# Maxima as extra rows of the stacked q: one product per key tile instead of two

### What is the reference?

```python
q, k, v = (qkv[0], qkv[1], qkv[2])
attn = jax.nn.softmax(jnp.einsum('bhnd,bhmd->bhnm', q, k) * scale, axis=-1)
o = jnp.einsum('bhnm,bhmd->bhnd', attn, v)
```

### What does the change do?

The unused 32 rows of the stack become part of the products. The k side (index 1) holds the selector there: GpSimd clears these rows for the whole stack and sets the ones, once, in place of `msel`. The q side (index 0) gets the rows of the maxima: VectorE copies the transposed rows from PSUM to `mrows`, as before but on partitions 96 to 127, and then copies them to four heads of the stack with a broadcast. `keys` is then one product of 128 rows per head. The order in `ticks` is changed as well. Left out below are only names of semaphores.

```diff
--- before.py
+++ after.py
@@ -295,7 +295,6 @@
         wproj_next, wfc2_next = carve(2, D), carve(2, D)
         vecs = carve(8)
         bias = carve(8)
-        msel = carve(HG, P, dt=BF16)
         L1W, L1B, L2W, L2B, PB, F2B, F1B = 0, 1, 2, 3, 4, 5, 6
         QB, KB, VB, HB, OB, FB = 0, 1, 2, 3, 5, 6
         Q_TERMS = (0, 0, 0, 1, 1, 2)
...
@@ -338,18 +337,26 @@
         def ticks(prep, tail, old, cur=True, fold=False, sq=False):
 
 
+            if cur:
+                yield "scores", 0, 0, 1
+            if tail:
+                yield "values", -1, 2, 0
+                yield "mrow", -1, 3, 0
+            if cur:
+                yield "max", 0, 0, 0
+            if prep:
+                yield "p_var", 1, 0, 0
             if tail:
                 yield "keys", -1, 3, 0
             if cur:
                 yield "mrow", 0, 0, 0
-            if prep:
-                yield "p_var", 1, 0, 0
             if old:
                 yield "t_fc2", -2, 0, 0
+            if tail:
+                yield "norm", -1, 2, 0
             if cur:
                 yield "scores", 0, 1, 0
             if tail:
-                yield "norm", -1, 2, 0
                 yield "keys", -1, 3, 1
             if prep:
                 yield "p_qk", 1, 0, 0
...
@@ -358,16 +365,13 @@
                 yield "max", 0, 1, 0
             if prep:
                 yield "p_res", 1, 0, 0
-            if cur:
-                yield "keys", 0, 0, 0
-            if sq:
-                yield "p_sq", 2, 0, 0
+            if fold:
+                yield "fold", 0, 0, 0
             if tail:
                 yield "values", -1, 3, 0
-            if fold:
-                yield "fold", 0, 0, 0
             if cur:
                 yield "mrow", 0, 1, 0
+                yield "keys", 0, 0, 0
                 yield "keys", 0, 0, 1
                 yield "scores", 0, 2, 0
             if tail:
...
@@ -378,39 +382,38 @@
                 yield "max", 0, 2, 0
             if tail:
                 yield "t_proj", -1, 0, 0
+            if cur:
+                yield "scores", 0, 3, 0
+                yield "values", 0, 0, 0
+            if sq:
+                yield "p_sq", 2, 0, 0
+            if cur:
+                yield "mrow", 0, 2, 0
+            if tail:
                 yield "t_sq", -1, 0, 0
             if cur:
-                yield "scores", 0, 3, 0
                 yield "keys", 0, 1, 1
-                yield "mrow", 0, 2, 0
-                yield "values", 0, 0, 0
+                yield "scores", 0, 3, 1
                 yield "norm", 0, 0, 0
-                yield "scores", 0, 3, 1
-                yield "keys", 0, 2, 0
             if prep:
                 yield "p_v", 1, 0, 0
+            if cur:
+                yield "keys", 0, 2, 0
+                yield "max", 0, 3, 0
             if tail:
                 yield "t_var", -1, 0, 0
             if cur:
-                yield "max", 0, 3, 0
+                yield "values", 0, 1, 0
             if tail:
                 yield "t_rstd", -1, 0, 0
             if cur:
                 yield "keys", 0, 2, 1
-                yield "values", 0, 1, 0
             if prep:
                 yield "scores", 1, 0, 0
             if cur:
                 yield "norm", 0, 1, 0
-                yield "mrow", 0, 3, 0
             if tail:
                 yield "t_fc1", -1, 0, 0
-            if prep:
-                yield "scores", 1, 0, 1
-            if cur:
-                yield "values", 0, 2, 0
-            if prep:
-                yield "max", 1, 0, 0
 
         def layers(eng, prefetch, fold_prep, fold_tail, rnd, chain_only, run=lambda u, steps: None):
 
...
@@ -424,7 +427,7 @@
             fold_prep(0, None)
             fold_tail(0, None)
             chain_only(first)
-            run(first, (("p_sq", 1, 0, 0), ("scores", 0, 0, 0), ("scores", 0, 0, 1), ("max", 0, 0, 0)))
+            run(first, (("p_sq", 1, 0, 0), ("scores", 0, 0, 0)))
             rnd(first, prep=True, tail=False, old=False, sq=True)
             rnd(second, prep=True, tail=True, old=False, sq=True)
             with eng.Fori(0, DEPTH - 1) as L:
...
@@ -520,13 +523,15 @@
             def _(pool):
                 credit(pool, "p_mid p_lo")
                 pool.memset(vaug, 1.0).then_inc(s_ones, 1)
-                pool.memset(msel, 0.0).then_inc(s_sel, 1)
-                pool.wait_ge(s_sel, 1)
+                pool.wait_ge(s_ones, 1)
+                pool.memset(stack[KROWS:P].rearrange("p a h s n -> p (a h s n)"), 0.0).then_inc(s_sel, 1)
                 for part in range(3):
-                    pool.affine_select(out=msel, in_=msel, compare_op=ALU.not_equal, fill=1.0,
-                                       base=-HG * part, pattern=[[-1, HG], [0, P]],
-                                       channel_multiplier=1).then_inc(s_sel, 1)
-                    pool.wait_ge(s_sel, part + 2)
+                    for b in range(2):
+                        for g in range(2):
+                            pool.wait_ge(s_sel, 4 * part + 2 * b + g + 1)
+                            sel = stack[KROWS:P, b, HG * g:HG * g + HG, 1]
+                            pool.affine_select(out=sel, in_=sel, compare_op=ALU.not_equal, fill=1.0, base=-HG * part,
+                                               pattern=[[-1, HG], [0, T2]], channel_multiplier=1).then_inc(s_sel, 1)
 
                 def split(u):
 
...
@@ -549,7 +554,7 @@
             def _(pe):
                 credit(pe, "p_vared p_qk_mm p_v_mm t_projected t_vared t_fc1 t_fc2 "
                            "a_scores a_mT a_keys a_pv")
-                pe.wait_ge(s_sel, 4)
+                pe.wait_ge(s_sel, 13)
                 pe.wait_ge(s_ones, 1)
                 pe.wait_ge(s_zero, 5)
 
...
@@ -644,9 +649,9 @@
                                 last.then_inc(sems["a_scores"], 1)
                     elif name == "mrow":
                         done(pe, "a_lo", u, i)
-                        done(pe, "a_mrows", u, i - 1)
+                        done(pe, "a_mcopied", u, i - 1)
                         for tt in range(2):
-                            last = pe.matmul(ps[0:32, 7, tt * P:tt * P + KT[tt]], mparts[0:KT[tt], ap, tt, :],
+                            last = pe.matmul(ps[KROWS:P, 7, tt * P:tt * P + KT[tt]], mparts[0:KT[tt], ap, tt, :],
                                              identb[0:KT[tt], 0:KT[tt]], start=True, stop=True)
                         last.then_inc(sems["a_mT"], 1)
                     elif name == "keys":
...
@@ -656,9 +661,8 @@
                             if hh % 2 == 0:
                                 done(pe, "a_exp", u, 2 * (2 * i + t - 1) + hh // 2)
                             o = ps[0:KT[t], 2 + hh // 2, (hh % 2) * NT:(hh % 2 + 1) * NT]
-                            pe.matmul(o, ks[:, HG * g + hh, b * NT + t * P:b * NT + t * P + KT[t]],
-                                      qs[:, HG * g + hh, b * NT:(b + 1) * NT], start=True, stop=False)
-                            last = pe.matmul(o, msel[:, hh, 0:KT[t]], mrows[:, ap, 0:NT], start=False, stop=True)
+                            last = pe.matmul(o, stack[:, par, HG * g + hh, 1, b * NT + t * P:b * NT + t * P + KT[t]],
+                                             stack[:, par, HG * g + hh, 0, b * NT:(b + 1) * NT], start=True, stop=True)
                             if hh % 2 == 1:
                                 last.then_inc(sems["a_keys"], 1)
                     elif name == "values":
...
@@ -862,8 +866,12 @@
                         dve.tensor_tensor(mp[:, :, 2 * HG:3 * HG], negres[:, ap], mp[:, :, HG:2 * HG], ALU.subtract).then_inc(sems["a_lo"], 1)
                     elif name == "mrow":
                         done(dve, "a_mT", u, i)
-                        done(dve, "a_keys", u, 2 * (2 * (i - 2) + 1) + 1)
-                        dve.tensor_copy(mrows[0:32, ap, 0:NT], ps[0:32, 7, 0:NT]).then_inc(sems["a_mrows"], 1)
+                        dve.tensor_copy(mrows[KROWS:P, ap, 0:NT], ps[KROWS:P, 7, 0:NT]).then_inc(sems["a_mcopied"], 1)
+                        done(dve, "a_keys", shift(u, -2), 15)
+                        done(dve, "a_mcopied", u, i)
+                        dve.tensor_copy(stack[KROWS:P, par, HG * g:HG * g + HG, 0, b * NT:(b + 1) * NT],
+                                        mrows[KROWS:P, ap, 0:NT].rearrange("p (a n) -> p a n", a=1).broadcast_to((P - KROWS, HG, NT))).then_inc(
+                                            sems["a_mrows"], 1)
                     elif name == "values":
                         done(dve, "a_pv", u, i)
                         done(dve, "a_logsum", u, i - 2)
```

More of the change, by code:

```diff
@@ L313, in early_fusion @@
             sem(n_)
-        for n_ in "a_scores a_max a_hi a_res a_mid a_lo a_mT a_mrows a_keys a_exp a_pv a_sums a_logsum a_rsum a_out".split():
+        for n_ in "a_scores a_max a_hi a_res a_mid a_lo a_mT a_mcopied a_mrows a_keys a_exp a_pv a_sums a_logsum a_rsum a_out".split():
             sem(n_)
@@ L775, in _ @@
             def _(dve):
```

(2 more changed lines are left out.)

### What did one profiled run look like?

The page is one execution under the profiler, slowest core; times in us unless marked ns, Lnnn a source line. Parts: engine busy times, 40 slices in busy tenths (PEclk is TensorE's granted clock), DMA queues, the critical chain, the costliest instruction groups (busy, mean ns, idle before and its releaser), DMA issues. The chain is left out here.

```text
span 5401.1 us, 106946 instructions
## 1 busy us (share of the span) xinstructions
PE 4734.3 (88%) x29773; PEld 2747.0 (51%) x29773; DVE 4210.1 (78%) x9915; ACT 3728.4 (69%) x6817; POOL 1800.1 (33%) x1049
## 2 busy tenths in 40 slices
PE   7988999989999989999899999587888788878876
PEld 2325666666666666666666665233333333333332
DVE  2017888878888778888788887299999999999997
ACT  4546777767777767777677777577676767667764
POOL 0001111101111011111111110377777777877775
PEclk9989999999999999999999999699999999999999
DMA  9974444424444334444244443277777777777775
GB/s 108 111 76 60 54 54 53 54 51 54 54 54 53 54 52 54 54 54 54 50 55 54 54 54 42 79 259 257 258 263 258 263 252 258 264 257 258 262 258 217
DMA packets 355956, 692.06 MB, mean 128 GB/s; under 512 B 44407, under 2 KB 290080, under 8 KB 355712
## 3 DMA queue, kind: packets, MB, share of 16 engines
q1 hardware_dynamic: 355712, 689.37, 54.2%
HBM read 523.03 MB, written 11.26 MB: 99 GB/s over the span
## 5 line engine op out<-in xcount | busy, mean ns | idle before, releaser
L1176 POOL TENSOR_TENSOR arena<-arena 128x916 f32<-128x916 f32 x512 | 1089.6, 2144 | 448.8 <-DMA arena<-rows_bc 386.9
L1505 DVE TENSOR_TENSOR_SCAN ps<-ps,arena 128x458 f32<-128x458 f32 x1024 | 1080.9, 1100 | 73.4 <-POOL arena L1176 57.1
L851 DVE TENSOR_REDUCE arena<-ps 128x2 f32<-128x394 f32 (+1 forms) x2048 | 1056.8, 556 | 60.0 <-PE ps L640 52.5
L746 ACT ACTIVATE arena<-ps 128x394 f32<-128x394 f32 (+1 forms) x2048 | 899.6, 491 | 117.4 <-PE ps L661 104.7
L1427 ACT ACTIVATE ps<-arena 128x456 f32<-128x456 f32 x1024 | 645.9, 643 | 477.3 <-DVE ps L1505 476.0
L536 POOL TENSOR_SCALAR arena<-arena 128x788 bf16<-128x788 f32 x128 | 108.5, 847 | 2601.1 <-DVE arena L826 2601.1
L659 PE MATMUL ps<-arena 96*128 96x197 bf16 (+1 forms) x4096 | 806.0, 252 | 46.0 <-DVE arena L866 35.7
L661 PE MATMUL ps<-arena 128*128 128x197 bf16 (+1 forms) x4096 | 801.6, 250 | 0.0
L1303 PE MATMUL ps<-arena,ident 128*128 128x458 f32 x1024 | 537.2, 608 | 249.1 <-DVE arena L1513 247.8
L1513 DVE TENSOR_TENSOR arena<-ps,arena 128x458 f32<-128x458 f32 x1024 | 589.9, 617 | 0.0
L640 PE MATMUL ps<-arena 96*128 96x197 bf16 (+1 forms) x4096 | 537.7, 252 | 7.7 <-DMA arena<-arena 5.9
(11 more groups left out here) (228 smaller groups left out, 7748.4 us busy)
## 6 DMA issues: line engine op xcount, KB each, us to landing
arena<-rows_bc SPq DMA_DIRECT2D x512, 916.0 KB, 4.7
arena<-arena SPq DMA_DIRECT2D x1536, 98.5 KB, 4.2
arena<-in_x SPq DMA_DIRECT2D x192, 196.0 KB, 18.9
out<-arena SPq DMA_DIRECT2D x32, 128.0 KB
rows_bc<-arena SPq DMA_DIRECT2D x64, 57.2 KB
out<-arena SPq DMA_DIRECT2D x32, 101.0 KB
arena<-in_txt SPq DMA_DIRECT2D x32, 32.0 KB, 4.1
arena<-in_L_tok_qkv_w SPq DMA_DIRECT2D x4, 192.0 KB
```

Of the source, the lines that this page charges most:

```text
L746: sc.activation(probs[0:KT[t], ap, t, 2 * j:2 * j + 2].rearrange("p b n -> p (b n)"), ps[0:KT[t], 2 + j, 0:2 * NT], ACT.Exp).then_inc(sems ...
L851: dve.tensor_reduce(negmax[0:KT[t], ap, t, 2 * j:2 * j + 2], ps[0:KT[t], j, 0:2 * NT].rearrange("p (b n) -> p b n", b=2), AX.X, ALU.max, n ...
L1176: pool.tensor_tensor(flat(inp[:, n % DEEP]), flat(du[:, par]), bcrep[:, n % RING, 0], ALU.mult).then_inc(sems["m_inp"], 1)
L1505: dve.tensor_tensor_scan(ps[:, 2 + k, 0:S2], ps[:, k, 0:S2], inp[:, n % DEEP, k], 0.0, ALU.mult, ALU.add).then_inc(sems["m_scan"], 1)
```

### How long did it take before?

| what | value |
|---|---|
| median of 3 runs | 5409.01 us (5408.01 to 5409.48) |
| the profiled execution | 5402.89 us, its span 5401.1 us |
| PE busy | 4734.3 us, 88% |
| DVE busy | 4210.1 us, 78% |
| ACT busy | 3728.4 us, 69% |
| POOL busy | 1800.1 us, 33% |
| L659 and L661, the two products of `keys` | x4096 each, mean 252 and 250 ns |
| L851, the maxima | x2048, mean 556 ns |
| L746, the exponential | x2048, mean 491 ns |

### Did it help?

Change in run time: +3.8%.

| what | before | after |
|---|---|---|
| median | 5409.24 us (5408.01 to 5417.79, 4 runs) | 5615.89 us (5596.5 to 5631.82, 4 runs) |
| ratio, 95% interval | 1 | 1.0377 (1.0342 to 1.0411) |
| span of the profiled execution | 5401.1 us | 5613.2 us |
| PE / DVE busy in the span | 4734.3 / 4210.1 us | 4616.2 / 4525.5 us |
| the addition after the projection (L838, L842 after): first of 128 | at 449.6 us | at 481.9 us |

The kernel became slower by 3.8%. The three stretches between those marks say where. Up to the first addition it is 32.3 us later; 8.8 us of that arise before the layers begin (GpSimd's first clearing starts at 383.74 us instead of 374.91), in a stage that the change does not touch. Between the first and the last addition lie 127 rounds: 2918.2 us before, 3098.0 us after, that is 22.98 and 24.39 us per round with the changes of layer in them, +179.8 us.

The account below looks back on a forecast made before the run. TensorE bounds the layers before, VectorE after, at 19.7 us plus 0.9 us of waits per round. 5409 − 243 (128 shorter rounds) + 30 (start of the layers) = 5196 us, 8 times in 10 between 5100 and 5330.

Parts of the forecast that it names:

- TensorE sets the pace, and 32 products taken out free 2.8 us of it per round: Layer rounds: TensorE, busy 937.64 of 1000 us, loses 32 overlapping second key products, about 2.8 us, needing about 18.3 us.
- A broadcast copy takes 0.45 us: VectorE's copy of 788 bf16 elements to four heads: 0.45 us, estimated between 0.35 and 0.60 us.
- Four copies add 1.8 us and VectorE needs 19.7 us: VectorE per round: 17.9 us before plus 1.8 us of copies, making it the busiest engine at 19.7 us.
- VectorE's waits of 4.6 us shrink to 0.9 us, by the new order, and a round takes 20.6 us: Layer rounds: the new order hides some VectorE waits, 0.9 us left; a round of 20.6 us saves 243 us in all.
- The start of the layers costs 30 us, once: Before TensorE's first layer product: GpSimd's clearing and twelve selections take 36 us where about 6 were hidden, +30 us once.
- The later stages stay: Stages after the layers: claimed untouched by the change.
- The way to a slower kernel: a copy at no fast rate, 0.95 us: Layer rounds: copy takes 0.95 us, VectorE needs 21.7, a round 23 us, about 5505 us total; chance of slower 0.12.

### Why was the prediction wrong?

The main cause of the slower kernel is VectorE: the broadcast copies cost 173 us (5443.09 us with them left out, so that the maxima are not subtracted, 5615.89 with them), while one product per key tile in place of two was worth only 93 us in the same order of steps. About 150 of the 173 are VectorE's own time, as a kernel showed that made the same copies into a tile that nobody reads (5592.69 us). The new order of steps that came with it costs another 123 us when it is given to the old products alone (5536.16 against 5413.61 us). The steps +123 − 93 + 173 lead from the kernel before to the changed one and so add up by themselves, to +203 against the 207 measured. The split depends on the path: with the old order the new products and their copies took 5800.66 us, so the order hurts the old products by 123 us and spares the new ones 185, and what the copies cost was measured in the new order alone.

- *TensorE sets the pace, and 32 products taken out free 2.8 us of it per round.* The count and the spacing of 0.09 us were right, but the round did not follow: 93 us for 128 rounds, or 118 us with the 25 us of the start added back, are 0.9 us per round. TensorE's busy share times the mean round went from 0.910 × 23.95 = 21.8 us to 0.879 × 23.07 = 20.3 us, 1.5 us and not 2.8. The granted clock fell from 0.98 to 0.94 between these two, so that a part of what was taken out came back as slower products: by these shares 0.5 and 1.4 us of a round are lost to the half clock, an estimate. And the single product was not free for VectorE: the copy of the rows out of PSUM moved to partitions 96 to 127, which the forecast put at nothing. There it no longer overlaps with its neighbours, and 0.82 us passed from the operation ahead of it to the one behind it, where it was 0.55. No run shows how much of the missing gain that is.
- *A broadcast copy takes 0.45 us.* It took 0.387 us in the mean of 512, and so less than the forecast had it. The Trainium skill, VectorE: DVE Perf Modes, Mode 4×_2P, says that a one-source operation on 16-bit data within SBUF can do four elements in a cycle; the trace agrees, as 788 elements in SBUF took 0.387 us and 197 out of PSUM 0.372.
- *Four copies add 1.8 us and VectorE needs 19.7 us.* Too low: from the start of the PSUM copy to VectorE's next operation it was 0.27 us before and 0.87 after, 0.60 us more, which four times would be 2.4 us. Of the 0.60 us the broadcast copy is 0.36; the rest lies between the two copies and in the lost overlap. VectorE was busy for 20.50 us of a steady round (2000.19 to 2024.12 us), where it had been for 18.17.
- *VectorE's waits of 4.6 us shrink to 0.9 us, by the new order, and a round takes 20.6 us.* This is the step that failed, and it alone turned the sign. In that round of 23.93 us VectorE still has 3.4 us without work, where it had 4.3 before, and TensorE has as much, where it had 1.2. With 20.5 us of work and waits of 0.9 us the round would be 21.4 us, shorter than the 22.50 of before. The forecast took the busier engine's sum and a small remainder for the round. But the two wait for each other in turn, each in its own fixed order: scores, maxima, their transposition, rows, products for the keys. VectorE's extra time lies in this chain: the four copies take 4 × 0.387 = 1.55 us of it in a round and cost 173/128 = 1.35 us of the round, so that little of them went into VectorE's waits, and the idle time of TensorE grew. VectorE's waits were to be partly for ScalarE and not for TensorE; in 1000 us of the layers the larger ones were 118 us for ScalarE and 40 for TensorE before, and 11 and 67 after. And the new order hid nothing when it was tried alone: it added 123 us.
- *The start of the layers costs 30 us, once.* Near: TensorE's first wait grew from 8.5 to 33.7 us, by 25. GpSimd's clearing and twelve selections took 30.5 us and not 36. The 1.9 us taken for a selection do not follow from the line that they were said to come from, which gives 0.73 × 1576/512 = 2.25 us; one took 1.66 us.
- *The later stages stay.* Right: 2033.3 us after the last addition in both.
- *The way to a slower kernel: a copy at no fast rate, 0.95 us.* The kernel became slower, but not by this way: the copy was fast. What was missing among the rivals is that a cheap copy costs too, when it stands in a chain that passes between the engines, and that the order alone could cost.

TensorE's clock was in no term. In the changed kernel it stands at 0.50 (1.2 GHz) for about 3.4 us of a round, behind waits of 1.06 and 0.42 us; filling such waits with idle products brought the mean back to 0.98 and gave 38 us net. The Trainium skill, TensorE: Matmul & The Clock Gate, What's actually happening, says that the clock is let up by activity and held down without it; that agrees with both runs. The length of the wait alone does not decide it: with the two old products in the new order TensorE waits about 1.0 us in every round too, is busy for 0.910 of the time, where one product without the copies leaves 0.879, and its clock is 0.98 in the mean.

### What carries over to other kernels?

When two engines pass work to each other several times in a round, ask for the sum along the chain and not for the busier engine's total: an engine at 94% may owe that to the chain's length as much as to its own work. Moving work from the busiest engine to the next one pays only if the receiving engine's added time, with the overlap that it loses, is less than what the round really gives back; here 0.9 us came back for 2.8 us freed, and about 1.35 us were paid for four copies of 0.39 us. Try the removal without its replacement first: it shows the ceiling, here 5443 us in the new order, already above the 5414 of before.

### What did the runs show of the hardware?

- The same copy is slower while GpSimd works. In the changed kernel it took 0.36, 0.37, 0.45 and 0.36 us within a round; the one of 0.45 began at 2015.85 us, and GpSimd was at work from 2015.23 to 2016.08. In the kernel that made the copies into a tile nobody reads, that copy took 0.53 us, from 1515.09 to 1515.62, beside three of 0.36 to 0.37, again beside GpSimd (1514.55 to 1515.40 us). The lines of the changed kernel:

```profile
2015.23 0.85 POOL L541 TENSOR_SCALAR arena<-arena 128x788 bf16<-128x788 f32 x1 [20.75 <-DVE arena L830]
2015.85 0.45 DVE L872 COPY arena<-arena 32x788 bf16<-32x788 bf16 x1
```

  Both end 0.22 us after GpSimd's operation, whenever they began, and so do all 124 such copies of either trace; the other 388 took 0.365 us in the mean. The copy out of PSUM took 0.372 us with GpSimd beside it and without. The Trainium skill, SBUF — State Buffer, Terms, names a port pair that VectorE and GpSimd arbitrate for; the longer copies fit that, though no run took GpSimd's work away.
- The overlap with its neighbours is a part of what an operation of VectorE costs. In two kernels with the same order of steps, whose programs for VectorE differ only in one copy of 32x197 elements out of PSUM and the wait ahead of it, the copy on partitions 0 to 31 started 0.10 us before the end of the operation ahead, and the next one 0.07 us before the end of the copy; on partitions 96 to 127 the copy and the next operation each started 0.03 us after the end of the one ahead.
- TensorE's clock fell behind waits of about 1 us: with 1.06 and 0.42 us in front, the granted clock was 0.50 for some 3.4 us of a round, and in the kernel with the first products for the keys put back ahead of the transposition, with 0.56 and 1.42 us, the projection took 2.53 us instead of 1.56. In the kernel before, with waits of at most 0.6 us for the maxima, it stood at 0.99 in the mean; with the two old products in the new order it stood at 0.98 with a wait of about 1.0 us in every round.
